# ScalarE empties turned rows, keys and queries; GpSimd applies angles and rotated rows

**Trace summary.** The page is one execution under the profiler, slowest core; times in us unless marked ns, Lnnn a source line. Parts: engine busy times, 40 slices in busy tenths (PEclk is TensorE's granted clock), DMA queues, the critical chain, the costliest instruction groups (busy, mean ns, idle before and its releaser), DMA issues.

```text
span 434.3 us, 7555 instructions
## 1 busy us (share of the span) xinstructions
PE 389.1 (90%) x2472; PEld 121.0 (28%) x2472; DVE 367.4 (85%) x654; ACT 312.7 (72%) x615; POOL 203.2 (47%) x340
## 2 busy tenths in 40 slices
PE   4929999999899999999899999999999989988983
PEld 3413223232323223232223232322323222322213
DVE  2338899999799998999899999999899989999215
ACT  1130078878787888878887888788887888788970
POOL 4661566347643565456744765356545634100100
PEclk9965599999999999999999999999999999999995
DMA  8160123014411352124411441135211441111121
GB/s 238 25 145 14 37 72 95 31 35 124 119 53 41 106 147 92 41 73 126 118 58 59 118 126 53 45 107 146 87 42 51 127 116 53 51 31 58 51 73 42
DMA packets 38203, 35.06 MB, mean 81 GB/s; under 512 B 10420, under 2 KB 31156, under 8 KB 37940
## 3 DMA queue, kind: packets, MB, share of 16 engines
q1 hardware_dynamic: 37300, 33.79, 27.8%
q10 hardware_dynamic: 864, 0.79, 0.9%
HBM read 9.53 MB, written 10.48 MB: 46 GB/s over the span
## 4 chain that ended last, share of the span: by engine, by line
PE 43%; DVE 31%; DMA 7%; SPq 7%; issue 5%; ACT 5%; POOL 1%; ACTq 0%; POOLq 0%
DVE neg_max L820 23%; PE ps_pv L559 17%; PE ps_max L539 10%; PE ps_exp L550 7%; SPq L278 5%; DMA den<-pv_spill 5%; ACT probs L694 4%; DVE qk L788 2%; PE ps_exp L508 2%; PE ps_max L493 1%; DVE turned L774 1%; SPq L336 1%; PE ps_exp L461 1%; DVE gated L796 1%; DVE rden_c L804 1%
## 5 line engine op out<-in xcount | busy, mean ns | idle before, releaser
L820 DVE TENSOR_REDUCE neg_max<-ps_max 128x1 f32<-128x512 f32 x512 | 319.1, 681 | 16.0 <-PE ps_max L539 13.7
L694 ACT ACTIVATE probs<-ps_exp 128x512 f32<-128x512 f32 x512 | 275.0, 605 | 56.5 <-PE ps_exp L550 56.1
L539 PE MATMUL ps_max<-k_stack,q_stack 64*128 64x512 bf16 x512 | 168.8, 396 | 21.7 <-DVE neg_max L820 16.1
L550 PE MATMUL ps_exp<-q_stack,k_stack 64*128 64x512 bf16 x512 | 159.7, 383 | 0.5 <-ACT probs L694 0.2
L559 PE MATMUL ps_pv<-probs,vals 128*32 128x512 f32 x1024 | 136.4, 604 | 1.0 <-ACT probs L694 0.6
L550 PEld LDWEIGHTS ps_exp<-q_stack,k_stack 64*128 64x128 bf16 x512 | 37.0, 93 | 138.7 <-ACT probs L694 103.0
L539 PEld LDWEIGHTS ps_max<-k_stack,q_stack 64*128 64x128 bf16 x512 | 37.3, 94 | 72.6 <-DVE neg_max L820 63.1
L930 POOL TENSOR_TENSOR max_cols<-neg_max,zeros 128x16 bf16<-128x16 f32 x32 | 7.0, 219 | 69.6 <-DVE neg_max L820 69.6
L559 PEld LDWEIGHTS ps_pv<-probs,vals 128*32 128x32 f32 x1024 | 20.2, 108 | 33.6 <-issue 19.7
L999 POOL TENSOR_TENSOR attnT<-num,rden 128x512 f32<-128x512 f32 x7 | 8.9, 1266 | 40.7 <-DMA rden<-rden_spill 40.7
L701 ACT ACTIVATE pv<-ps_pv 128x512 f32<-128x512 f32 x32 | 19.1, 598 | 6.2 <-PE ps_pv L559 6.2
(11 more groups left out here) (106 smaller groups left out, 327.0 us busy)
## 6 DMA issues: line engine op xcount, KB each, us to landing
pv_spill<-pv SPq DMA_DIRECT2D x31, 256.0 KB, 2.0
k_stack<-parts SPq DMA_DIRECT2D x48, 128.0 KB, 2.4
q_stack<-parts SPq DMA_DIRECT2D x42, 128.0 KB, 2.5
x_in<-x_dram SPq DMA_DIRECT2D x8, 256.0 KB, 3.0
out_dram<-y SPq DMA_DIRECT2D x8, 256.0 KB, 2.3
num<-pv_spill SPq DMA_DIRECT2D x7, 256.0 KB
rden<-rden_spill SPq DMA_DIRECT2D x7, 256.0 KB
q_stack<-zeros_dram SPq DMA_DIRECT2D x10, 128.0 KB, 3.2
```

The costliest lines, as they stand in the source:

```text
L539: mm(dve_bank("scores", m, g)[:, :], q_stack[b % 2][at, pair, qt * P:(qt + 1) * P], k_stack[b % 2][at, pair, :], start=True, stop=True).th ...
L550: mm(act_bank("exp", t, g)[:, :], k_stack[b % 2][at, pair, kt * P:(kt + 1) * P], q_stack[b % 2][at, pair, :], start=True, stop=True).then_ ...
L694: activation(probs[:, t % STEPS, g, :], act_bank("exp", t, g)[:, :], ACT.Exp, scale=SCALE).then_inc(act_taken, 1)
L820: vec.tensor_reduce(neg_max[unit % 2][:, g, c // T, c % T:c % T + 1], dve_bank("scores", m, g)[:, :], AX_X, ALU.max, negate=True).then_inc ...
```

**Old kernel.**

| what | value |
|---|---|
| median of 3 runs | 437.24 us (436.24 to 440.32) |
| profiled execution, its time | 436.35 us |
| profiled execution, its span | 434.3 us |
| PE busy | 389.1 us (90%) |
| DVE busy | 367.4 us (85%) |
| ACT busy | 312.7 us (72%) |
| POOL busy | 203.2 us (47%) |
| chain that ended last, by engine | PE 43%, DVE 31%, DMA 7%, SP queue 7%, issue 5%, ACT 5%, POOL 1% |
| DMA moved | 35.06 MB, mean 81 GB/s |

**Reference program.**

```python
xn = layernorm(x)
ct_q, ct_kv = xn @ Wd_q + bd_q, xn @ Wd_kv + bd_kv
query = heads(ct_q @ Wu_q + bu_q) + heads(rope(ct_q @ Wq_r + bq_r))
key   = heads(ct_kv @ Wu_k + bu_k) + heads(rope(xn @ Wk_r + bk_r))
value = heads(ct_kv @ Wu_v + bu_v)
attn = softmax(query @ key.T / sqrt(16 + 64 + 64))
a = merge(attn @ value) @ Wo + bo
r = sigmoid(xr @ W_r.T); k = square(relu(xk @ W_k.T))     # xr, xk mix xn with the row before
out = x + a + r * (k @ W_v.T)
# rope: out0 = x0*cos - x1*sin, out1 = x1*cos + x0*sin
```

**Patch.** For batches 1 to 7, `turn`, `k` and `q` become jobs of ScalarE in its four banks. ScalarE adds the bias while it empties the bank; GpSimd then multiplies turned rows by `trig` in place, and adds `rot` to keys and queries in place before it splits them. VectorE keeps batch 0. The matmul of `turn` moves from step -46 to -48 and that of `q` from -34 to -36, and the split of queries from -33 to -34.

```diff
 AT = {
-    "turn": -46, "swap": -45, "sum": -42, "rot": -41, "k": -38, "split_k": -37, "rest_k": -35, "q": -34, "split_q": -33, "rest_q": -31,
+    "turn": -48, "trig": -47, "swap": -45, "sum": -42, "rot": -41, "k": -38, "split_k": -37, "rest_k": -35, "q": -36, "split_q": -34, "rest_q": -31,
...
-ACT_JOBS = ("xT", "vals", "ffn_r", "ffn_k")
-DVE_JOBS = ("turn", "k", "q", "ffn_v", "out")
+ACT_JOBS = ("xT", "vals", "ffn_r", "ffn_k", "turn", "k", "q")
+DVE_JOBS = ("ffn_v", "out")
...
             def swap(n):
-                sp.wait_ge(dve_taken, DVE_TURN["turn", n] + 1)
+                sp.wait_ge(turned_ready, n)
...
             def turn(n):
                 pe.wait_ge(act_taken, ACT_TURN["xT", n] + 1)
-                dve_free("turn", n)
-                mm(dve_bank("turn", n)[:, :], folded[:, F_TURN, :], xT[:, 1:1 + S],
-                   start=True, stop=True).then_inc(dve_ready, 1)
+                act_free("turn", n)
+                mm(act_bank("turn", n)[:, :], folded[:, F_TURN, :], xT[:, 1:1 + S],
+                   start=True, stop=True).then_inc(act_ready, 1)
...
+            def take_turn(n):                      # ScalarE
+                filled("turn", n)
+                if n > 1:
+                    act.wait_ge(rotated_ready, n - 1)
+                activation(turned[:, :], act_bank("turn", n)[:, :], ACT.Identity,
+                           bias=b_fold[:, TURN:TURN + 1]).then_inc(act_taken, 1)
+
+            def take_keys_queries(name, n):        # ScalarE
+                filled(name, n)
+                i, bias = (0, BIAS_K) if name == "k" else (1, BIAS_Q)
+                act.wait_ge(rest_ready, 2 * n - 1 + i)
+                activation(qk[:, i, :], act_bank(name, n)[:, :], ACT.Identity,
+                           bias=b_fold[:, bias:bias + 1]).then_inc(act_taken, 1)
...
-            def turn_rows(n):                      # VectorE
-                filled("turn", n)
-                if n > 1:
-                    dve.wait_ge(rotated_ready, n - 1)
-                vec.scalar_tensor_tensor(turned[:, :], dve_bank("turn", n)[:, :], b_fold[:, TURN:TURN + 1], trig[:, :],
-                                         ALU.add, ALU.mult).then_inc(dve_taken, 1)
...
-            def take_rotated(name, n):             # VectorE
-                filled(name, n)
-                i, bias = (0, BIAS_K) if name == "k" else (1, BIAS_Q)
-                dve.wait_ge(rot_landed, 2 * DMA * n)
-                dve.wait_ge(rest_ready, 2 * n - 1 + i)
-                vec.scalar_tensor_tensor(qk[:, i, :], dve_bank(name, n)[:, :], b_fold[:, bias:bias + 1],
-                                         rot[:, i, :], ALU.add, ALU.add).then_inc(dve_taken, 1)
...
+            def turn_rows(n):                      # GpSimd
+                pool.wait_ge(act_taken, ACT_TURN["turn", n] + 1)
+                gp.tensor_tensor(turned[:, :], turned[:, :], trig[:, :], ALU.mult).then_inc(turned_ready, 1)
...
             def split_qk(n, name):                 # GpSimd
-                pool.wait_ge(dve_taken, DVE_TURN["kq"[name], n] + 1)
+                pool.wait_ge(act_taken, ACT_TURN["kq"[name], n] + 1)
+                pool.wait_ge(rot_landed, 2 * DMA * n)
+                gp.tensor_tensor(qk[:, name, :], qk[:, name, :], rot[:, name, :], ALU.add).then_inc(summed_ready, 1)
+                pool.wait_ge(summed_ready, 2 * (n - 1) + name + 1)
```

More of the change, by code:

```diff
@@ L57 @@
 AT = {
-    "load_x": -68, "stats": -59, "aggregate": -58, "rstd": -58, "xn": -56, "xT": -52, "turn": -46, "swap": -45,
-    "sum": -42, "rot": -41, "k": -38, "split_k": -37, "rest_k": -35, "q": -34, "split_q": -33, "rest_q": -31,
+    "load_x": -68, "stats": -59, "aggregate": -58, "rstd": -58, "xn": -56, "xT": -52, "turn": -48, "trig": -47, "swap": -45,
+    "sum": -42, "rot": -41, "k": -38, "split_k": -37, "rest_k": -35, "q": -36, "split_q": -34, "rest_q": -31,
     "stack": -31, "zero": -25, "mix_r": -28, "vals": -26, "ffn_r": -22, "mix_k": -21, "ffn_k": -16, "square": -15,
@@ L230, in build @@
         swap_landed = sem("swap_landed")
+        turned_ready = sem("turned_ready")
         rotated_ready = sem("rotated_ready")
@@ L233, in build @@
         rot_cleared = sem("rot_cleared")
+        summed_ready = sem("summed_ready")
         part1_ready = sem("part1_ready")
@@ L307, in spread_rotated @@
                 else:
-                    sp.wait_ge(dve_taken, DVE_TURN["q", n - 1] + 1)
+                    sp.wait_ge(summed_ready, 2 * (n - 1))
                 for i in range(2):
@@ L465, in turn, with first_turn @@
                 pe.wait_ge(act_taken, ACT_TURN["xT", n] + 1)
-                dve_free("turn", n)
-                mm(dve_bank("turn", n)[:, :], folded[:, F_TURN, :], xT[:, 1:1 + S],
-                   start=True, stop=True).then_inc(dve_ready, 1)
+                act_free("turn", n)
+                mm(act_bank("turn", n)[:, :], folded[:, F_TURN, :], xT[:, 1:1 + S],
+                   start=True, stop=True).then_inc(act_ready, 1)
             def keys(n):
-                dve_free("k", n)
-                mm(dve_bank("k", n)[:, :], folded[:, F_K, :], xT[:, 1:1 + S],
-                   start=True, stop=True).then_inc(dve_ready, 1)
+                act_free("k", n)
+                mm(act_bank("k", n)[:, :], folded[:, F_K, :], xT[:, 1:1 + S],
+                   start=True, stop=True).then_inc(act_ready, 1)
             def queries(n):
-                dve_free("q", n)
-                mm(dve_bank("q", n)[:, :], folded[:, F_Q, :], xT[:, 1:1 + S],
+                act_free("q", n)
+                mm(act_bank("q", n)[:, :], folded[:, F_Q, :], xT[:, 1:1 + S],
+                   start=True, stop=True).then_inc(act_ready, 1)
+            def first_turn():
+                pe.wait_ge(act_taken, ACT_TURN["xT", 0] + 1)
+                dve_free("turn", 0)
+                mm(dve_bank("turn", 0)[:, :], folded[:, F_TURN, :], xT[:, 1:1 + S],
                    start=True, stop=True).then_inc(dve_ready, 1)
@@ L611, in _ @@
             pe.wait_ge(act_taken, ACT_TURN["fold_kv", 0] + 1)
-            turn(0)
+            first_turn()
             first_keys_queries()
@@ L653, in take_xT @@
                 if n > 0:
-                    act.wait_ge(dve_ready, DVE_TURN["q", n - 1] + 1)
+                    if n == 1:
+                        act.wait_ge(dve_ready, DVE_TURN["q", 0] + 1)
                     act.wait_ge(mixed_ready["r"], n)
@@ L723, in step @@
                     take_ffn_k(n)
+                n = due("turn", t)
+                if n is not None:
+                    take_turn(n)
+                for name in "kq":
+                    n = due(name, t)
+                    if n is not None:
+                        take_keys_queries(name, n)
             for i, job in enumerate(("fold_q", "fold_kv")):
@@ L739, in _ @@
                 stack_part(act, 0, r, "q")
+            act.wait_ge(biased, 1)
             take_values(0)
@@ L768, in mean_variance, with turn_first_rows @@
                 vec.tensor_scalar(var_eps[:, :], mean_var[:, :, 1], EPS, None, ALU.add).then_inc(var_ready, 1)
-            def turn_rows(n):
-                filled("turn", n)
-                if n > 1:
-                    dve.wait_ge(rotated_ready, n - 1)
-                vec.scalar_tensor_tensor(turned[:, :], dve_bank("turn", n)[:, :], b_fold[:, TURN:TURN + 1], trig[:, :],
+            def turn_first_rows():
+                filled("turn", 0)
+                vec.scalar_tensor_tensor(turned[:, :], dve_bank("turn", 0)[:, :], b_fold[:, TURN:TURN + 1], trig[:, :],
                                          ALU.add, ALU.mult).then_inc(dve_taken, 1)
@@ L826, in step @@
                     reduce_rows(t + LEAD)
[L827 to L833, removed]
                 n = due("ffn_v", t)
@@ L871, in _ @@
             dve.wait_ge(trig_in, DMA)
-            turn_rows(0)
+            turn_first_rows()
             vec.tensor_scalar(cols[:, OMU_R:OMU_K + 1], cols[:, MU_R:MU_K + 1], -1.0, 1.0,
@@ L1016, in step @@
                     mix("k", n)
+                n = due("trig", t)
+                if n is not None:
+                    turn_rows(n)
                 n = due("sum", t)
@@ L1048, in _ @@
             gp.memset(rot[:, :, :], 0.0).then_inc(rot_cleared, 1)
+            pool.wait_ge(trig_in, DMA)
             pool.wait_ge(omu_ready, 1)
```

**Effect.** Slower: a run takes 0.68% more time than it did.

The change made the kernel slower: 440.92 us median (439.41 to 443.93, 20 runs) against 438.06 us (436.08 to 440.52, 20 runs), a ratio of 1.0068 with a 95% interval of 1.0051 to 1.0084. 430 us with a range of 423 to 438 had been forecast.

A forecast was written before the change was run, and what follows sets the result against it. VectorE and TensorE were taken to share the limit, each busy about 50.7 of 53 us. Of 15.7 us off VectorE, half of TensorE's about 14 us idle was expected back: 437.2 - 7 = 430 us, range 423 to 438.

The forecast's parts named there:

- TensorE's matmuls stay: While 21 emptyings leave VectorE, TensorE's matmuls were said to stay; no time was counted for them.
- The gain forecast: Whole kernel: about half of some 14 us of TensorE idle time comes back, 437.2 - 7 = 430 us.
- 15.7 us off VectorE: Batches 1 to 7, 21 emptyings leave VectorE: 10.5 us for keys and queries plus 5.2 for turned rows.
- half of TensorE's idle time: Over the seven changed batches, some 330 us, TensorE idles about 14 us; half was expected back.
- TensorE's own chain: Steady stretch: TensorE, only 2.3 us idle in 53, binds once VectorE is relieved, so not all 15.7 us come back.
- The costs of the moved work: ScalarE gains 21 operations, 11.3 to 12.7 us; GpSimd gains 21, 26.7 us, with nothing counted for GpSimd.
- that allowance: ScalarE's exponentials show 605 ns each but 537 ns of busy time, so its added cost starts at 11.3 us.
- The strongest way to the other side: ScalarE's extra work delays exponentials, nearly all 12.7 us land, VectorE returns 7: 443 us; slower by over 1%: 0.10.

**Why the prediction was wrong.**

**The main cause of the loss is a move in time, not the change of engine.** The change makes the matmul for turned rows two steps earlier in the program. With that one number put back, and all three emptyings still on ScalarE and the sums on GpSimd, the kernel took 437.46 us beside 437.16 for the kernel before (ratio 0.9998). With that number alone changed in the kernel before, it took 439.21 us (ratio 1.0050), with the same stretches as the changed kernel. Two things are seen to make it costly; the move was tested only as a whole, and no run put the matmul in a third place. In the steady part the matmul now stands in one step with the feed-forward's key matmul, so that TensorE makes no score tile for 1.9 us. Cut into stretches of eight steps, from one emptying of the product of probabilities and values to the next, its new stretch grows by 0.75 to 0.86 us in the batches where it varies least from run to run, and its old one shrinks by 0.6. At the start it stands before the first score tiles instead of behind four of them, waits 0.69 us for its input, and the first such emptying comes 1.6 us later. The prediction said that TensorE's matmuls stay. They did in number and length; where they stand was in the diff and got no term in the sum. That is the step that gave the sign. The queries' matmul was moved by two steps too; it kept its new place in the run with 437.46 us, so it is no part of the loss, but its own effect was not run apart.

**The gain forecast was nil.** The prediction took 15.7 us off VectorE and expected about 7 back, half of TensorE's idle time. With the move undone the change gave 0.3 us the other way, inside the noise. Nor did ScalarE eat a gain: with VectorE's 21 operations cut to 8 columns and given to nobody, the kernel took 435.52 us beside 437.16, and the profiled run shows 1 us of its gain at the start. In the steady part, the stretch of keys and queries stayed at 11.30 us while VectorE's busy time in it fell from 11.26 to 10.52. The reasoning that failed is that an engine which is 95% busy gives back a share of what it is spared. The share was wrong because the time of such a job is not its only price. A job that TensorE writes and another engine empties costs three things here: TensorE's time (1.0 to 1.1 us for a float32 matmul of 512 columns), the emptying (0.75 us on VectorE), and one of the three banks that VectorE empties in turn, its ring. A stretch with one or two such jobs is 0.6 us longer for each of them than the same stretch in the last batch, which has none (11.41 and 10.10 us), and either the first or the last price alone suffices for that (the two stretches are the one with the turned rows and the one with keys and queries, 12.01 and 11.30 us before):

- the matmul alone: in ScalarE's banks, with the matmul whole, the stretches stay at 12.01 and 11.33 us although VectorE does nothing for these jobs (437.46 us); it waits 0.30 to 0.32 and 0.24 us for score tiles behind each of them instead;
- the bank alone: in VectorE's banks, with matmul and emptying both cut to 8 columns, they stay at 12.01 and 11.29 us (431.50 us, with most of the gain at the start), with a wait of 0.50 us on VectorE behind each job;
- neither: in ScalarE's banks with the matmul cut, they fall to 11.48 and 10.66 us (426.06 us). What is left over the 10.10 us of the plain stretch is a wait of 0.52 us on VectorE behind the queries' job alone. With ScalarE's emptyings cut too it is 0.39 us and the stretch 10.52, so for the queries something else remains; their matmul stands two steps earlier in these kernels, and what it costs there stays open.

So the change took away the emptying and the bank, and TensorE's matmul, enough by itself, held the time where it was. For turned rows, whose matmul stood at its old place in all three cases, this is clean; for keys and queries the third case differs from the second in the place of the queries' matmul as well. The first theory after the result, that only the two engines' times coincide, fell with the middle case. That the bank costs because VectorE has one score tile less to live on during TensorE's 1 us of probabilities times values is read from the traces (the wait of 0.50 us is absent for turned rows and keys when the job is out of the ring); a ring of four banks was not tried.

**Right in the prediction.** TensorE's own chain does bind once VectorE is relieved (in the changed kernel 63% of the chain that ended last is TensorE's, 43% before); the mistake was to think that half of its idle time could be had. The costs of the moved work were near: ScalarE gained 11.8 us of busy time (forecast 11.3 to 12.7), GpSimd 26.3 (26.7), and GpSimd's are free: with its added operations cut the kernel stayed at 440.09 us. VectorE's busy time fell by 12.1 us and not 15.7: the rows gave the length of one emptying, 0.75 us, while the next instruction begins before it ends, so that each of the 21 gave back about 0.58 us of busy time. For ScalarE the prediction had made that allowance. **The strongest way to the other side** was named as ScalarE holding exponentials back. It was not that: cutting ScalarE's 21 emptyings moved 426.06 to 424.34 us when TensorE's matmuls were cut too, and with them whole there was no loss to explain. The slower side was reached by another way.

The Trainium skill, page "Perfetto Trace Analysis", section "Identifying the Most-Contended Engine", counts occupancy on VectorE as a fair measure of closeness to its limit and advises to work on the most-contended engine first. By occupancy that was VectorE, 11.26 of 11.30 us in one stretch; the runs show that taking 1.1 us of its work away shortened that stretch by nothing. The same page, section "Optimization Strategy", says that gaps which repeat on the engine that should be full can mean that there are too few PSUM buffers for the next tile. The traces agree for turned rows and keys: the 0.50 us wait behind a nearly empty job went when the job left the ring of three. That more banks would close it was not tried.

**What to carry to other kernels.**

When a producer feeds a consumer through few banks, count for each job its time on the producer, its time on the consumer and its slot in the ring; moving it off the consumer pays only if the other two are not each enough to hold the pace. Before moving work between engines, cut the operation to a few columns where it stands: one run told that 21 operations, 15.7 us by the rows, were worth 1.6 us. And read the schedule numbers of a diff as carefully as the engines: look what already stands in the step that a job is moved to, both in the steady loop and in the first pass through it, where here one matmul two steps earlier cost 1.6 us.

**What the runs showed of the hardware that was not expected.**

- The first stretch of the run is more sensitive than the steady one. TensorE's granted clock falls to 0.50, 1.2 of its 2.4 GHz, while TensorE is idle for 7.5 us from 22.7 us on, and stays there up to 56 us or more, and a float32 matmul of 512 columns takes 2.0 us there against 1.0 to 1.1 later. Cutting the 21 matmuls to 8 columns in VectorE's banks gained 2.8 us before the first emptying of `ps_pv` and nothing per stretch afterwards, though only three of the 21 lie there.
- The clock's return varies and did not decide the start. These windows are of the kernel before, of the changed kernel and of the one with the move put back. In the first the clock is back at 1.00 from 57 us on, in the other two from about 62 us. Yet the third is only 0.3 us behind the first at the first emptying of `ps_pv`, and 1.3 us ahead of the second.

```profile
55.00:60.00 5.00, 4.37 (x18) 0.82 (x15) 5.00 (x9) 3.60 (x7) 3.31 (x8) 0.86 0.38 94
```

```profile
55.00:60.00 5.00, 5.00 (x15) 0.96 (x15) 5.00 (x9) 2.58 (x5) 4.22 (x8) 0.50 0.26 70
60.00:65.00 5.00, 4.88 (x31) 0.96 (x28) 4.26 (x8) 3.61 (x9) 4.51 (x6) 0.76 0.30 81
```

```profile
55.00:60.00 5.00, 5.00 (x20) 0.99 (x22) 5.00 (x10) 4.27 (x8) 4.24 (x8) 0.50 0.50 130
60.00:65.00 5.00, 5.00 (x32) 1.10 (x25) 3.66 (x10) 2.94 (x8) 2.70 (x4) 0.78 0.04 9
```

- ScalarE's emptyings of 128x512 that add a bias column took 687 ns each; those of the same shape without one took 596 to 612 ns, whether they copied or applied tanh or relu. No run took the column alone away.
